# Reordering ScalarE's casts and gelus, and GpSimd's cast of v, in a fused gated-attention and mixture kernel

**Trace summary.** One profiled execution on the slowest core, in us unless ns is written; L12 is line 12 of the kernel. 1 busy time (PEld: TensorE's weight loads), 2 busy tenths in 40 slices (PEclk: granted clock), 3 DMA queues, 4 the chain that ended last, 5 costly groups with the idle time before them and its releaser, 6 DMA issues.

```text
span 1215.2 us, 33234 instructions
## 1 busy us (share of the span) xinstructions
PE 1102.7 (91%) x12496; PEld 812.1 (67%) x12496; DVE 1000.1 (82%) x2018; ACT 817.4 (67%) x1816; POOL 315.7 (26%) x231
## 2 busy tenths in 40 slices
PE   2239999999999999999999999999999999999997
PEld 1137777777776777767676776767677676767764
DVE  4786988889798888979888897979889797978754
ACT  4558586677768676775867677586767758677442
POOL 2332232312233231323323132332313233221200
PEclk9999999999999999999999999999999999999999
DMA  6831040312003031310303121030303003020000
GB/s 242 282 112 63 20 140 19 122 35 104 35 22 134 17 121 35 104 35 25 130 17 121 35 104 35 29 127 17 121 35 104 35 30 125 0 88 19 1 19 18
DMA packets 42774, 87.41 MB, mean 72 GB/s; under 512 B 6257, under 2 KB 15089, under 8 KB 42097
## 3 DMA queue, kind: packets, MB, share of 16 engines
q1 hardware_dynamic: 42736, 86.91, 20.8%
HBM read 78.25 MB, written 8.65 MB: 72 GB/s over the span
## 4 chain that ended last, share of the span: by engine, by line
DVE 35%; PE 25%; ACT 19%; issue 15%; DMA 2%; POOL 1%; DVEq 1%; SPq 0%; ACTq 0%; POOLq 0%
PE hid L901 14%; PE y L901 6%; ACT hid L426 5%; DVE hid L594 4%; ACT decay L468 4%; DVE hid L596 4%; DVE C_l L626 3%; ACT gv_h L448 3%; DVE Ct L618 3%; DVE gv_l L606 3%; ACT C_h L480 2%; DVE gv_l L603 2%; DVE x L668 2%; DVE uc L660 2%; DVE st L649 2%
## 5 line engine op out<-in xcount | busy, mean ns | idle before, releaser
L901 PE MATMUL hid<-xT_h,w_h 128*128 128x256 f16 x1024 | 280.4, 274 | 2.6 <-ACT hid L426 0.9
L901 PE MATMUL hid<-xT_h,w_l 128*128 128x256 f16 x1024 | 280.1, 274 | 0.0
L901 PE MATMUL hid<-xT_l,w_h 128*128 128x256 f16 x1024 | 280.1, 274 | 0.0
L426 ACT ACTIVATE hid<-hid,b1s 128x256 f32<-128x256 f32 x512 | 205.9, 475 | 64.5 <-DVE gv_l L606 39.6
L901 PE MATMUL y<-w_l,gv_h 128*128 128x512 f16 x512 | 194.0, 379 | 0.0
L901 PE MATMUL y<-w_h,gv_h 128*128 128x512 f16 x512 | 194.0, 379 | 0.0
L901 PE MATMUL u_lora<-a,gv_h 128*128 128x128 f16 x1024 | 150.6, 220 | 28.1 <-ACT gv_h L448 17.2
L446 ACT ACTIVATE gv_h<-hid 128x512 f16<-128x512 f32 x128 | 80.2, 626 | 131.9 <-DVE hid L594 131.8
L468 ACT ACTIVATE decay<-decay,acol 128x128 f32<-128x128 f32 x512 | 154.3, 387 | 5.9 <-DMA decay<-mscr 5.7
L901 PE MATMUL y<-w_h,gv_l 128*128 128x512 f16 x512 | 149.2, 380 | 0.0
L406 POOL TENSOR_TENSOR st<-st,mhalf 128x16 f32<-128x16 f32 x32 | 102.4, 3199 | 164.1 <-DVE st L651 164.1
(11 more groups left out here) (187 smaller groups left out, 2430.8 us busy)
## 6 DMA issues: line engine op xcount, KB each, us to landing
decay<-mscr SPq DMA_DIRECT2D x64, 512.0 KB, 5.4
xin<-in_x SPq DMA_DIRECT2D x16, 512.0 KB, 3.5
kin<-in_ctx_T SPq DMA_DIRECT2D x16, 512.0 KB, 8.8
vin<-in_ctx_tok SPq DMA_DIRECT2D x16, 512.0 KB, 3.4
xres<-in_x SPq DMA_DIRECT2D x16, 512.0 KB, 8.2
out<-xoo SPq DMA_DIRECT2D x16, 512.0 KB, 2.8
hid<-in_w1t SPq DMA_DIRECT2D x2, 1024.0 KB, 9.4
xoo<-in_w2t SPq DMA_DIRECT2D x2, 1024.0 KB, 9.6
```

The costliest lines, as they stand in the source:

```text
L426: act.activation(hid[:, int(second), i % 2, k * T:(k + 1) * T], H[i % 2][:, k * T:(k + 1) * T], ACT.Gelu_apprx_tanh, bias=b1s[:, 2 * i + k ...
L901: return pe.matmul(out_, l, r, start=start, stop=stop, skip_group_check=True)
```

**Timings so far.**

| | before |
|---|---|
| time, median of 3 runs | 1215.77 us (1215.56 to 1215.94) |
| the profiled execution, its time / its span | 1216.9 us / 1215.2 us |
| TensorE (PE) busy | 1102.7 us, 91% |
| VectorE (DVE) busy | 1000.1 us, 82% |
| ScalarE (ACT) busy | 817.4 us, 67% |
| GpSimd (POOL) busy | 315.7 us, 26% |
| granted TensorE clock | 0.998 |
| one step of the loop, from 441.40 to 512.10 us | PE 68.17, DVE 60.78, ACT 50.12, POOL 19.17 us busy of 70.70 |
| in it, from 460.00 to 475.00 us | PE 15.00, DVE 11.09, ACT 12.10, POOL 2.19 us busy of 15.00 |

**Computes.**

```python
x = x + tanh(g_xattn[0]) * xattn(layernorm(x), ctx, ctx, ...)
x = x + tanh(g_ffn[0]) * ffn(layernorm(x), ...)
...
D = exp(log_D - max_log_D)                       # decay, causal
C = (q k^T / sqrt(dh)) * D                       # weighted scores
normalizer = maximum(abs(C.sum(-1)), exp(-max_log_D))
h = (C / (normalizer + EPS)) @ v                 # then normalised per head
...
probs = softmax(x @ W_r.T + b_r); w_topk, idx_topk = top_k(probs, 2)
for k in range(2):
    h = gelu(x @ W1.T + b1 + z1[k] @ B1 * SCALING)
    y = h @ W2.T + b2 + z2[k] @ B2 * SCALING
    res = res + w_topk[:, k:k+1] * y
```

**Modification.** On ScalarE, at inner step 3, the casts of the first two weighted score tiles (`c_high(m, 0)`) are issued before any gelu of that step; in the program order they come right behind the exps of step 2. Then come gelu of step 2 for expert 2, and gelu of step 3 for expert 1; before, the order was the other way round, with the casts last. On GpSimd the cast of v (pair m) goes behind the router's pow (pair t), and its wait on the second normalisation of the pair before goes. VectorE's low part of v goes behind the tail of the router in the same manner.

```diff
--- before.py
+++ after.py
@@ -360,22 +360,20 @@
                                            pattern=[[1, P]], channel_multiplier=-1).then_inc(c_pool.sem, 1)
                     pool.wait_ge(c_pool.sem, 10 + NE)
                     pool.tensor_copy(identh[:, :], ident[:, :]).then_inc(c_pool.sem, 1)
+                if ok(t):
+
+                    pool.wait_ge(ro_d.sem, ro_d.at(t, 16))
+                    apart(pool, t, passed)
+                    pool.tensor_tensor(pe_[:, :], euler[:, :], ex[:, :], ALU.pow).then_inc(ro_e.sem, 1)
                 if ok(m):
 
                     if past(m - 1):
                         pool.wait_ge(av_p.sem, av_p.at(m - 1, 4))
-                        apart(pool, m - 1, passed)
-                        pool.wait_ge(xn_d.sem, xn_d.at(m - 1, 2))
                     apart(pool, m - 1, passed)
                     pool.wait_ge(ld_v.sem, ld_v.at(m, 16))
                     apart(pool, m, passed)
                     v4 = vin[:, :, :].rearrange("p b (h e) -> p b h e", e=DH)
                     pool.tensor_copy(vaug[0][:, :, :, 0:DH], v4).then_inc(cp_v.sem, 1)
-                if ok(t):
-
-                    pool.wait_ge(ro_d.sem, ro_d.at(t, 16))
-                    apart(pool, t, passed)
-                    pool.tensor_tensor(pe_[:, :], euler[:, :], ex[:, :], ALU.pow).then_inc(ro_e.sem, 1)
                 if ok(m):
                     causal(m, 0)
                 if ok(p):
@@ -515,14 +513,15 @@
                     if i == 4 and ok(m):
                         c_high(m, 2)
                         evacuate(m, 0)
+                    if i == 3 and ok(m):
+                        c_high(m, 0)
+                    if i == 3 and ok(t):
+                        gelu(t, 2, True)
                     if i != 1 and ok(t):
                         gelu(t, i, False)
                     if i == 4 and ok(m):
                         c_high(m, 4)
-                    if i == 3 and ok(t):
-                        gelu(t, 2, True)
                     if i == 3 and ok(m):
-                        c_high(m, 0)
                         act.wait_ge(em_p.sem, em_p.at(m, 1))
                         if past(m - 1):
                             act.wait_ge(po_d[1].sem, po_d[1].at(m - 1, 2))
@@ -823,12 +822,12 @@
                             apart(dve, p - 1, passed)
                             dve.bn_aggr(bn[:, 0, 0, 6:8], bn[:, 0, 0, 0:6])
                             dve.bn_aggr(bn[:, 0, 1, 6:8], bn[:, 0, 1, 0:6]).then_inc(ln1.sem, 1)
+                        if ok(t):
+                            router(t, True)
                         if ok(m):
                             dve.wait_ge(cp_v.sem, cp_v.at(m, 1))
                             tt(vaug[1][:, :, :, 0:DH], vin[:, :, :].rearrange("p b (h e) -> p b h e", e=DH),
                                vaug[0][:, :, :, 0:DH], ALU.subtract).then_inc(cp_v.sem, 1)
-                        if ok(t):
-                            router(t, True)
                     elif ok(t):
                         sums(t, i - 1)
                     if i == 6 and ok(p):
```

**Estimate beforehand.** TensorE was taken as the bound, busy 68.2 of 70.7 us per step, leaving only its waits to win. 0.6 + 0.7 = 1.3 us per step, up to 19 us, less a quarter: about 14 us, 1202 us, range 1194 to 1212.

**Outcome.** The kernel now needs 1.6% less time.

| | before | after |
|---|---|---|
| time, median | 1215.86 us (1215.56 to 1216.46, 4 runs) | 1196.49 us (1196.29 to 1196.63, 4 runs) |
| ratio to before | | 0.9839, 95% interval 0.9827 to 0.9852 |
| span of the profiled execution | 1215.2 us | 1194.9 us |
| one step of the loop | 70.76 us | 69.30 us |
| granted TensorE clock | 0.998 | 0.998 |

A forecast was written before the change was run, and what follows sets the result against it.

The forecast's parts named there:

- The casts of the score tiles ahead of table load and gelus: ScalarE, casts at the end of the exps: VectorE's sums start 1.4 us earlier, of which 0.6 us per step survives.
- The step that failed: TensorE's remaining waits: two, on gt and gv_h, hang on a VectorE and ScalarE chain and total 1.65 us per step.
- the long one on gv_h: TensorE's wait on gv_h: 17.2 us in 28 times, the long one about 0.95 us per step, can be won.
- the one on gt: TensorE's wait on gt: 11.0 us in 16 times, 0.7 us per step, can be won.
- The move of v: GpSimd's cast of v behind the pow falls where VectorE has 1.28 us idle: 0.7 us per step won.
- The quarter taken off for collisions that move elsewhere: Discount on the whole gain of up to 19 us, for collisions that move elsewhere, leaving about 14 us.
- The sum of 1.3 us per step: Casts 0.6 plus cast of v 0.7 us per step, on 14 or 15 steps: up to 19 us.
- The route to a slower kernel: v's low part beside GpSimd's masks, both stretch, next sums late: 0.3 us per step net loss, 1220 us; slower 0.04.

**Why the prediction held, and where its steps missed.**

The forecast was 1202 us in a range of 1194 to 1212 us; measured were 1196.49 us. The direction, the range and the two sources of gain (VectorE comes earlier, and a collision with GpSimd goes) were right. The gain was set too small, 14 us instead of 19.4, and one step named the wrong wait.

- **The main cause: TensorE's waits on gv_h, shortened from two sides.** gv_h is the float16 high part of the gelu'd hidden tiles: VectorE adds, ScalarE casts, TensorE multiplies. TensorE was 100% busy at inner step 3, where ScalarE's order changed, so the gain had to come from its waits later in the step, and did: its waits on the two gv_h casts fell from 20.7 to 4.0 us in the whole kernel. A steady step of the loop had three of them, 0.23, 0.33 and 0.95 us, and has one of 0.24 us; with 0.17 us more that was lost at the first two places and that no wait names, this is 1.44 us. The step fell by 1.46 us, from 70.76 to 69.30 us, and 14 such steps make the whole gain. With ScalarE's new order alone, which takes the first two, the kernel took 1205.87 us (70.01 us per step); with the move of v alone, which cuts the last, 1207.58 us (70.00 us per step): two nearly equal halves that add up.
- **The casts of the score tiles ahead of table load and gelus, said to bring VectorE 1.4 us ahead of which 0.6 survives: right, sizes a little low.** Measured from TensorE's wait for xoo, the output sum of the pair before, in the same step (457.73 us before, 451.21 after), VectorE's sums start at 11.57 us before and 10.08 after, 1.49 us earlier; the tiles of the last pair start at 21.71 before and 20.97 after, 0.74 us earlier. A new wait of 0.66 us for TensorE's score tiles stands just ahead of them and takes nearly all the rest of the lead, as forecast.
- **The step that failed: where the lead is paid out.** The two waits that the forecast counted on were the long one on gv_h and the one on gt (the gates of the pair after the next), and the gv_h wait it gave to the move of v; so the 0.6 us of the casts was to come from gt, put at 0.7 us per step. That wait went from 11.0 to 10.9 us. First, 0.7 was a mean of 16 that held a single wait of 3.8 us from outside the steady loop; a steady step had 0.42. Second, the lead was paid out earlier, at the two waits on gv_h of 0.23 and 0.33 us, to which the forecast gave no price (of the 28 waits on the second cast it used the long one of each step alone). There TensorE's matmul still follows ScalarE's second cast by 0.06 us, as before, so TensorE became 0.73 us earlier there, just as much as VectorE, and met gt as late as before: 0.41 us. The same holds for the last wait, which stayed at 0.95 us with ScalarE's part alone. That the 0.6 us came near the 0.75 us measured owes something to luck: it was checked against the wrong waits.
- **The move of v, said to give 0.7 us per step: right.** The addition that took 1.41 us beside GpSimd's cast takes 0.69 us, and the wait behind it fell from 0.95 to 0.24 us. With a second cast of v put back in the old place, which feeds neither VectorE nor TensorE, the 1.41 and the 0.95 us were back, and the kernel took 1208.80 us. The Trainium skill, "SBUF — State Buffer", section "Who interferes with whom", says that "A DVE instruction with two SBUF inputs contends with a GpSimd instruction that reads SBUF"; this addition has two SBUF inputs, and the trace agrees, with 0.72 us lost beside a cast of 1.06 us.
- **The quarter taken off for collisions that move elsewhere: wrong.** This is the term that made the forecast gain too small. The collisions did move: VectorE's low part of v grew from 1.20 to 1.93 us beside GpSimd's masks and the first low parts of the scores from 1.29 to 1.78 us. But the first fell into the 1.28 us in which VectorE had waited for TensorE ahead of the copy of u_lora, and behind the second VectorE still waits 0.83 us for the gelu, so neither cost anything. The sum of 1.3 us per step, without the discount, would have been 18 us over 14 steps. The route to a slower kernel, that the stretched low part of v would make the next sums late, did not come about for the same reason.
- **The order of the gelus.** With the casts ahead but the gelus in their old order the kernel took 1196.76 us, the same as the whole change. This part of the change is neutral; VectorE then waits for the gelu instead of for TensorE's score tiles.

**What to carry to other kernels.**

A lead won on a helper engine was paid out once here, at the first waits of the saturated engine behind it, which were long enough to take all of it (0.73 us); from there both were early by the same amount, and the later waits stayed. A lead longer than these waits was not measured. So list that engine's waits in the order of one steady step, by the timeline, and don't spread a total of waits evenly. When two engines collide, ask what the slowed instruction feeds: a collision that stretched VectorE by 0.72 us cost 0.71 us per step on the way to TensorE's next input, and one of 0.73 us cost nothing where VectorE would have been idle.

**What the runs showed of the hardware.**

- The length of the GpSimd instruction is not what VectorE loses beside it. A cast of 128x1024 that takes 1.06 us cost the addition beside it 0.72 us. GpSimd's pow on 128x16 takes 3.18 us, and additions and products with two SBUF inputs that run inside it keep their 0.68 to 0.69 us. From the timeline of after, GpSimd first:

```profile
479.96 3.18 POOL L404 TENSOR_TENSOR st<-st,mhalf 128x16 f32<-128x16 f32 x1 [6.40 <-DVE st L650]
```

VectorE inside that stretch:

```profile
481.94 0.68 DVE L593 TENSOR_TENSOR hid<-hid,rb 128x512 f32<-128x512 f32 x1
482.66 0.69 DVE L595 TENSOR_TENSOR hid<-hid 128x512 f32<-128x512 f32 x1
```

  The Trainium skill, "SBUF — State Buffer", section "Terms", describes the port pair that VectorE and GpSimd share as held for the full instruction. For the cast the trace is near that: the addition starts 0.86 us before the cast ends and loses 0.72 us. For the pow it is not, and not for the masks either: VectorE's low part of v starts 2.87 us before the two masks end (442.75 us and 3.12 us long), yet it takes 1.93 us instead of 1.20 and ends ahead of them. There the measurement decides. Spans on GpSimd are rough, and no run shows what decides how much VectorE loses.
- The idle times that the profile names for TensorE are too small by some tenths. Measured from the wait for xoo, the matmul behind the wait of 0.23 us starts at 26.91 us before and at 26.50 in the same place after, so 0.41 us were lost there; with the next wait, the two places together gave back 0.73 us, where 0.56 us had been named. The idle time is counted from the modelled end of the matmul before. Ahead of 477.71 us after the change eight such matmuls start 0.11 us apart (0.91 us from 476.80 us on), but the row of 1.07 us gives the last one 0.27 us.
